# Values' products six slots behind the scores, and two tiles of the projection inside attention

## The chip, the cores and the metric

The kernel runs on the 8 NeuronCores of one Trainium2 chip, as one launch without exchange between cores. The time is the device time of the slowest core in microseconds. Each core has TensorE (PE; its weight loads are PEld), VectorE (DVE), ScalarE (ACT), GpSimd (POOL) and SyncE (SP, which here only issues DMAs). Each engine runs its own instruction list in order; semaphores tie the lists together.

## The reference

Two sequences of 512 rows with 1024 columns go through two decoder layers. Every sublayer ends in `x = layernorm(x + sublayer(x))`.

```
layer 0: attention    q, k, v = x @ w_attn.T (32 heads of 32), rotary q and k, causal softmax(q k / sqrt(32)) v
                      + gate * softmax(q ak / sqrt(1024)) av over 10 prefix rows, then @ w_proj.T
         cross        fake_quant(x) @ fake_quant(ctx), 8 bits with scale and zero point
         ffn          x @ W_base.T + b + a mixture of 4 low-rank experts chosen by a router
layer 1: attention with one key and value head and a linear bias; cross attention over ctx;
         a gated feed-forward with products of rounded 8-bit values
```

Four cores share a sequence. Layer 0 is computed by each of them for all 512 rows, layer 1 for the core's own 128 rows.

## The kernel before, in words

`stage_attention0` holds layer 0's attention, `stage_dense` the projection behind it, the quantised product and the feed-forward of layer 0, `stage_layer1` the rest. Between stages stands a barrier of all engines. The 512 rows are four tiles of 128 rows. Almost every product is done in three passes of 16-bit parts (high x high, high x low, low x high).

**Slots.** Attention goes over 8 groups of 4 heads. The order of its work is written out by hand as slots: every engine runs a loop `for s in range(SLOTS)` and does in slot s what belongs to it, so a slot is not a time but a place in each engine's list. A unit is one head and one tile of queries; there are 128, one for each slot from START = 16 on. Four units are a window (one tile of queries, four heads), 16 a round (one group). Within a round the tiles come in the order 0, 3, 2, 1, and causality makes their keys 128, 512, 384 and 256 long. A unit passes through the slots so: scores on TensorE, two units at once in each even slot (L333); bias and maximum on VectorE in the same slot (L529); two exponentials on ScalarE a slot later (L488, L489); the low part of the probabilities on VectorE two slots later (L70, `a_probs`); their transpose by a DMA that SP issues three slots later (L226); the values' products on TensorE ATTEND = 7 slots later (L265 to L267, `attend`).

A window's result is normalised in VectorE's slot 11 after the window's first (L540 to L545), turned on TensorE in slot 12 (L406), copied by ScalarE to `yT_h` in slot 13 (L505) and split by VectorE to `yT_l` in slot 14, which raises `yt_lo`. The values' products of a window go to bank `OB[w % 2]`, so its first unit waits until the window two before has been split:

```
def attend(u):
    g, w, j = u // ROUND, u // G, u % G
    if j == 0:
        wait(pe, yt_lo, w - 1)
    pe.wait_ge(turned[u % RING], 16 * (u // RING + 1))
```

TensorE's order in a slot is: scores, `attend`, the prefix's product, six products of the next group's projection (L290), then the turning of y and smaller work. VectorE's order in a slot is: the low part of an earlier unit, the two maxima of the slot's scores, `normalise` (third slot after a window's first), the split of v, prefix work, the split of `yT_l` (in slots with s % 4 == 2), and the rest. The next group's projection exists up to slot 127. From slot 128 to 155 only scores, softmax and values of the last group and what follows them are left.

**Work moved into attention's end.** `context_sums` (L383) forms the column sums of the quantised context in banks LIN[0] and LIN[1], half h = 1 in slot 132 and h = 0 in slot 136. `project_out` (L394 to L396) does steps k = 0 to 6 of the eight of the output projection for tile 0 in slots 140 to 146, also in LIN[0] and LIN[1]; each step is six products of 512 columns. Rows of `x` are loaded into `m.x` by four DMAs at slot 125 (L259), behind a wait until GpSimd no longer needs that memory as the weights' staging.

**Dense.** The sequence is proj 0, 1, 2, quant 0, proj 3, quant 1, ffn 0, ... (`SEQ`). A projection of one tile is 48 products (L863), of which tile 0 has only the last six left. VectorE adds the rows of x (L1105), forms the layer norm (L732 to L748) with a root on GpSimd (L759), and the rows are turned (L875), rounded to 8 bits (L965, L1068, L1070) and so on. Ahead of the second tile VectorE prepares the router's constants (`counts`, up to L1049), which needs a logarithm from ScalarE (L981); ScalarE's list has three weight pieces (L951) ahead of that.

Of the kernel before, what the change touches and what calls it, by code (L numbers as in the profile page):

```python
# [24 lines left out]
P = 128  # L25
# [11 lines left out]
WS = 256.0  # L37
QS = HD ** -0.5
BIG = 3.0e38
EPS = 1e-5  # L40
# [38 lines left out]
def stage_attention0(nc, m, d):  # L79
    with ExitStack() as ctx:  # L80
# [7 lines left out]
        SLOTS = START + UNITS + 3 * G  # L88
        ORDER = (0, 3, 2, 1)
        EXP, LOW, TURN, ATTEND = 1, 2, 3, 7  # L90

# [96 lines left out]

        COLS_AT = {NG * ROUND + 8: 0, NG * ROUND + 4: 1}
        PROJ_AT = {NG * ROUND + 12 + k: k for k in range(KT - 1)}  # L190

# [19 lines left out]
        with nc.Block() as block:  # L211
            @block.sync
            def _(sp):
                def load_w(lg, n):

                    if lg:
                        sp.wait_ge(w_first, n + 1)
                    sp.dma_start(w_st[:, n * WK:(n + 1) * WK, :], d["w_attn"][lg, :, n * WK:(n + 1) * WK, :])\
                        .then_inc(w_in[n], 16)

                def turn_probs(u):

                    n = key_len(u)
                    sp.wait_ge(exp_lo, u + 1)
                    wait(sp, av_done, u - RING + 1)
                    sp.dma_start(probsT[:, u % RING, 0:2 * n].rearrange("p (c q) -> p c q", q=P), probs[:, u % RING, 0:2 * n], transpose=True)\  # L226
                        .then_inc(turned[u % RING], 16)

                def load_piece(n):
                    if n >= STAGING:  # L230
                        sp.wait_ge(p_done, 2 * (n - STAGING + 1))
                    src = d["ctx_rows"][:, n, :] if n < KT else d["w_proj"][:, n - KT, :]
                    sp.dma_start(p_st[n % STAGING], src).then_inc(p_in[n % STAGING], 16)
                for n, (t, k) in enumerate(XT):
                    if n < 4:
                        load_w(0, n)
                    sp.dma_start(x_at(n), d["xT"][:, t, k, :]).then_inc(xT_in[n], 16)
                for dst, src in ((m.ident, d["c_ident"]), (bias, d["c_mask"]), (bm, d["c_bm"])):
                    sp.dma_start(dst[:, :], src).then_inc(const_in, 16)
                sp.dma_start(pre[:, :, :], d["preT"]).then_inc(const_in, 16)  # L240
                sp.dma_start(cos[:, :, :, :], d["c_cos"]).then_inc(const_in, 16)
                sp.dma_start(sin[:, :, :, :], d["c_sin"]).then_inc(const_in, 16)
                sp.dma_start(gate[:, :], d["L0_attn_gating"].partition_broadcast(P)).then_inc(const_in, 16)
                for dst, src in ((m.q1_scale, d["L0_xattn_x1_scale"]), (m.q1_zp, d["L0_xattn_x1_zp"]),
                                 (m.q2_scale, d["L0_xattn_x2_scale"]), (m.q2_zp, d["L0_xattn_x2_zp"])):
                    sp.dma_start(dst[:, :], src.partition_broadcast(P)).then_inc(q_in, 16)
                for n in range(4):
                    load_w(1, n)
                for n in range(STAGING):
                    load_piece(n)  # L250
                for s in range(SLOTS):
                    if (u := unit(s, TURN)) is not None:
                        turn_probs(u)
                    if s in LOAD_AT:
                        load_piece(LOAD_AT[s])
                    if s == ROUND * NG - 3:
                        sp.wait_ge(w_lo, 4 * (NG - 2))
                        for t in range(TT):
                            sp.dma_start(m.x[:, t, :], d["x"][t * P:(t + 1) * P, :]).then_inc(x_in, 16)  # L259
                sp.wait_ge(x_in, 16 * TT)  # L260

            @block.tensor
            def _(pe):
# [88 lines left out]
                def prefix_scores(g):  # L352

                    if g + 1 < NG:
                        pe.wait_ge(lin_evac, 2 * (TT * (g + 1) + 1))
                        pe.wait_ge(v_lo, TT * (g + 1) + 1)
                    pe.wait_ge(z_step, g + 1)
                    pe.transpose(LIN[0][0:GP, AVT], avT[:, g % 2, :, :].rearrange("p g n -> p (g n)"), m.ident[:, :])\
# [16 lines left out]
                def context_sums(h):  # L375
                    if h:
                        pe.wait_ge(qkt_lo, 2 * NG)
                        pe.wait_ge(ones_done, 1)
                        pe.wait_ge(p_done, 2 * KT)
                    else:  # L380
                        pe.wait_ge(at_lo, NG)
                    for k in range(KT):
# [3 lines left out]

                def project_out(k):
                    if k == 0:
                        pe.wait_ge(col_done, 2)
                        pe.wait_ge(p_done, 2 * PIECES)  # L390
                    pe.wait_ge(yt_lo, TT * k + ORDER.index(0) + 1)
                    for h in range(2):
                        cols = slice(h * HALF, (h + 1) * HALF)
                        pe.matmul(LIN[h][:, :], m.yT_h[:, k, 0:P], m.s1h[:, k, cols], start=(k == 0), stop=False)  # L394
                        pe.matmul(LIN[h][:, :], m.yT_h[:, k, 0:P], m.s1l[:, k, cols], start=False, stop=False)
                        pe.matmul(LIN[h][:, :], m.yT_l[:, k, 0:P], m.s1h[:, k, cols], start=False, stop=False)  # L396

# [10 lines left out]
                for s in range(SLOTS):  # L408
# [20 lines left out]
                    if s in PROJ_AT:  # L429
                        project_out(PROJ_AT[s])  # L430
                    if (g := attending(s, PS_AT)) is not None:
# [5 lines left out]
            def _(act):  # L437
# [40 lines left out]
                for s in range(SLOTS):  # L478
# [31 lines left out]
                    if s - 2 in COLS_AT:  # L510
                        h = COLS_AT[s - 2]
                        act.wait_ge(col_ready, 2 - h)
                        act.activation(m.cols[:, h * HALF:(h + 1) * HALF], LIN[h][:, :], ACT.Copy, scale=m.q1_off[:, 0:1])\
                            .then_inc(col_done, 1)
# [251 lines left out]
def stage_dense(nc, m, d):  # L766
    with ExitStack() as ctx:
# [8 lines left out]
        NE, R, NACT = 16, 8, 4  # L776
        EX = NE * R + NE
        ln = Norm(ctx, sem, nc, "de")
        qaT = sb("qaT", [P, KT, T], BF16)
# [39 lines left out]
        FREE_FROM = -(-2 * (KT * EX + C) // C)  # L819
        ORDER = (*range(FREE_FROM, KT), *range(FREE_FROM))  # L820

# [8 lines left out]
        with nc.Block() as block:  # L830
            @block.sync
            def _(sp):
                def load_piece(n):
                    if n >= STAGING:
                        sp.wait_ge(p_done, n - STAGING + 1)
                    sp.dma_start(p_st[:, n % STAGING, :], d["w_base"][:, ORDER[n], :]).then_inc(p_in[n % STAGING], 16)
                sp.dma_start(active[:, :], d["L0_ffn_active"].partition_broadcast(P)).then_inc(consts, 16)
# [20 lines left out]
            def _(pe):  # L858
# [19 lines left out]
                for n, (layer, t) in enumerate(SEQ):  # L878
# [20 lines left out]
                    for h in range(2):  # L899
                        wait(pe, evac, 2 * (n - 2) + h + 1)  # L900
                        if layer == "proj":
                            three_passes(n, h, lambda k, low: (m.yT_l if low else m.yT_h)[:, k, at], m.s1h, m.s1l, True,
                                         0 if n else KT - 1).then_inc(mm_ready, 1)
                        elif layer == "quant":
# [29 lines left out]
                def turn_values(t):  # L934
                    pe.wait_ge(kvt_done, t + 1)
                    pe.transpose(VALUES[:, t * P:(t + 1) * P], m.kvT[:, t * P:(t + 1) * P], m.ident[:, :])

# [10 lines left out]
            def _(act):  # L948
                def piece(n):
                    act.wait_ge(p_in[n % STAGING], 16 * (n // STAGING + 1))  # L950
                    act.activation(w_h[:, ORDER[n], :], p_st[:, n % STAGING, :], ACT.Copy, scale=WS).then_inc(p_hi, 1)  # L951

                def rows_turned(n):
                    layer, t = SEQ[n]
                    act.wait_ge(ln.normed, n + 1)
                    if layer == "ffn":

                        act.activation(m.x[:, t, :], ln.rows[:, n % 2, :], ACT.Copy, scale=sel[:, t:t + 1]).then_inc(saved, 1)
                    else:
# [14 lines left out]
                def keys_values(t):  # L974
                    act.wait_ge(kvt_ready, t + 1)
                    act.activation(m.kvT[:, t * P:(t + 1) * P], KV[t % 2][:, 0:P], ACT.Copy).then_inc(kvt_done, 1)

# [27 lines left out]
            def _(dve):  # L1005
# [45 lines left out]
                def rows_turned(n):  # L1051
                    layer, t = SEQ[n]
                    for h in range(2):
                        if layer == "ffn":
# [4 lines left out]
                            if t == 0:  # L1059
                                dve.tensor_scalar(own, new, sel[:, 0:1], None, ALU.mult).then_inc(own_turned, 1)  # L1060
                            else:
                                dve.scalar_tensor_tensor(out=own, in0=new, scalar=sel[:, t:t + 1], in1=own,
                                                         op0=ALU.mult, op1=ALU.add).then_inc(own_turned, 1)
# [60 lines left out]
            def _(pool):  # L1124
# [7 lines left out]
                def piece(n):  # L1132
                    pool.wait_ge(p_hi, n + 1)
                    scaled_lo(w_l[:, ORDER[n], :], p_st[:, n % STAGING, :], w_h[:, ORDER[n], :], p_done)

# [37 lines left out]
def stage_layer1(nc, m, d, out):  # L1173
    with ExitStack() as ctx:
# [115 lines left out]
        with nc.Block() as block:  # L1290
# [35 lines left out]
            def _(pe):  # L1326
# [14 lines left out]

                pe.transpose(SC[1][:, (TT - 1) * P:], m.kvT[:, (TT - 1) * P:], m.ident[:, :]).then_inc(v_turned, 1)
                for g in range(NG):
# [567 lines left out]
```

## Time and profile before

| | us |
|---|---|
| median of 3 runs | 614.76 (614.33 to 616.79) |
| profiled execution, its own time | 617.05 |
| its span on the slowest core (core 7) | 615.0 |
| spans of the 8 cores | 597.1 to 615.0 |
| TensorE busy | 516.4 (84%) |
| VectorE busy | 444.3 (72%) |
| ScalarE busy | 339.5 (55%) |
| GpSimd busy | 280.6 (46%) |

All microseconds inside the trace count from the span's start on core 7. Attention's slots with projection run until about 254, its end until 300, the dense stage from 301 to about 438. In a timeline a row is the start, the duration, engine, line, operation, output<-inputs, shape, count of merged instructions, and in brackets the idle time of the engine just before it and what ended that. Matmuls are pipelined: a product's row is as long as its passage, while the next may start 0.22 us after it. "PEclk" is the granted clock, 1.00 for 2.4 GHz and 0.50 for 1.2 GHz.

### The profile page before, as it was taken

What the parts mean: (1) busy time and instruction counts of PE and PEld (TensorE: products, weight loads), DVE (VectorE), ACT (ScalarE), POOL (GpSimd) and SP (SyncE); (2) the same over time, 40 slices, a digit from 0 to 9 for tenths busy, and PEclk for the clock granted to TensorE, in tenths of its full rate; (3) what the DMA queues carried; (4) which work ended last, traced back from release to release, by engine and by line L of the source; (5) the groups of instructions that cost most, each with busy time, mean ns of one, the idle gap of its engine ahead of it and who ended that gap; (6) DMA issues with size and microseconds to landing.
All of it is one profiled execution on the core that took longest, in us unless ns stands there. A gap on an engine that the chain in (4) does not pass through costs nothing. (4 is left out here: it accounts for less than half of the span.)

```text
span 615.0 us, 13048 instructions; the slowest of 8 cores (597.1 to 615.0 us)
## 1 busy us (share of the span) xinstructions
PE 516.4 (84%) x4748; PEld 313.0 (51%) x4748; DVE 444.3 (72%) x1106; ACT 339.5 (55%) x806; POOL 280.6 (46%) x340
## 2 busy tenths in 40 slices
PE   4668999999999999779798799989979597888652
PEld 1333656565656465534343455555856374884220
DVE  3448989898989888565358887786358496785665
ACT  4347979797878877555062322221259593756110
POOL 0446777796868672300068721213347470316200
PEclk9796999999999999978798989999989799889956
DMA  8654989999979674936172540000389912469200
GB/s 249 201 171 116 185 174 170 189 166 185 190 165 183 145 109 81 209 69 103 20 280 68 182 178 2 1 2 0 129 286 282 280 54 99 177 206 223 51 1 34
DMA packets 101552, 86.29 MB, mean 140 GB/s; under 512 B 90096, under 2 KB 91504, under 8 KB 99952
## 3 DMA queue, kind: packets, MB, share of 16 engines
q1 hardware_dynamic: 99024, 72.60, 48.5%
q0 software_dynamic: 2464, 12.85, 8.5%
q8 instruction: 38, 0.62, 0.5%
q14 instruction: 26, 0.21, 0.1%
HBM read 66.29 MB, written 0.52 MB: 109 GB/s over the span
## 5 line engine op out<-in xcount | busy, mean ns | idle before, releaser
L290 PE MATMUL bank<-a_w_h,xT 128*128 128x384 f16 x512 | 150.2, 338 | 15.4 <-DVE a_w_l L70 7.8
L488 ACT ACTIVATE a_probs<-bank,a_nmax 128x128 f16<-128x128 f32 (+3 forms) x128 | 68.6, 536 | 35.7 <-DVE a_nmax L529 30.1
L290 PE MATMUL bank<-a_w_l,xT 128*128 128x384 f16 x256 | 86.6, 338 | 0.0
L290 PEld LDWEIGHTS bank<-a_w_h,xT 128*128 128x128 f16 x512 | 51.1, 100 | 50.5 <-issue 10.5
L529 DVE CUSTOM_DVE_ANT_0 bank<-bank,a_bias 128x128 f32<-128x128 f32 (+3 forms) x128 | 60.4, 510 | 22.0 <-PE bank L333 18.7
L489 ACT ACTIVATE bank<-bank,a_nmax 128x128 f32<-128x128 f32 (+3 forms) x128 | 65.4, 511 | 0.0
L70 DVE SCALAR_TENSOR_TENSOR a_probs<-bank,a_probs 128x128 f16<-128x128 f32 (+3 forms) x128 | 61.1, 481 | 4.2 <-ACT bank L489 3.8
L674 POOL TENSOR_TENSOR a_t<-a_qk,a_cos 128x256 f32<-128x256 f32 x32 | 25.9, 808 | 71.6 <-ACT a_qk L452 52.1
L265 PE MATMUL bank<-a_v_h,a_probsT 128*128 128x32 f16 x320 | 38.0, 180 | 8.4 <-DMA a_probsT<-a_probs 4.4
L265 PEld LDWEIGHTS bank<-a_v_h,a_probsT 128*128 128x128 f16 x320 | 27.3, 97 | 30.0 <-issue 16.3
L656 POOL TENSOR_TENSOR a_w_l<-x,a_w_h 128x768 f16<-128x768 f32 x24 | 39.4, 1642 | 2.0
L863 PE MATMUL bank<-de_w_h,xT 128*128 128x512 f16 x128 | 39.4, 379 | 0.0
L266 PE MATMUL bank<-a_v_l,a_probsT 128*128 128x32 f16 x320 | 36.9, 177 | 0.0
L267 PE MATMUL bank<-a_v_h,a_probsT 128*128 128x32 f16 x320 | 36.9, 177 | 0.0
L759 POOL TENSOR_TENSOR de_rstd<-de_ve,de_half 128x1 f32<-128x1 f32 x12 | 6.6, 550 | 64.0 <-DVE de_ve L740 64.0
L863 PE MATMUL bank<-s,yT_h 128*128 128x512 f16 x100 | 31.6, 399 | 3.4 <-PEq L65 2.3
L678 POOL TENSOR_TENSOR a_t<-a_qk,a_sin 128x128 f32<-128x128 f32 x64 | 33.5, 543 | 0.0
L290 PEld LDWEIGHTS bank<-a_w_l,xT 128*128 128x128 f16 x256 | 25.6, 100 | 10.3 <-issue 2.0
L446 ACT ACTIVATE a_w_h<-x 128x768 f16<-128x768 f32 x32 | 27.1, 846 | 6.1 <-DMA x<-in_w_attn 6.0
L70 DVE SCALAR_TENSOR_TENSOR l_pT_l<-bank,l_pT_h 128x512 f16<-128x512 f32 x32 | 22.1, 689 | 11.4 <-ACT l_pT_h L1504 11.1
L1362 PE MATMUL bank<-ident,l_probs 128*128 128x128 f32 x128 | 21.5, 294 | 7.9 <-issue 6.5
L489 ACT ACTIVATION_READ_ACCUMULATOR bank<-bank,a_nmax 128x1 f32 x128 | 28.1, 220 | 0.0
(315 smaller groups left out, 1500.7 us busy)
## 6 DMA issues: line engine op xcount, KB each, us to landing
x<-in_w_attn POOLq DMA_DIRECT2D x24, 384.0 KB, 4.9
de_p_st<-in_w_base SPq DMA_DIRECT2D x8, 512.0 KB, 3.9
s<-in_w_q SPq DMA_DIRECT2D x1, 4096.0 KB, 15.6
l_s<-in_w_xq SPq DMA_DIRECT2D x4, 1024.0 KB, 10.1
l_s<-in_w_o SPq DMA_DIRECT2D x1, 4096.0 KB, 16.3
s<-in_w_xk SPq DMA_DIRECT2D x1, 4096.0 KB, 30.0
l_s<-in_ctxT SPq DMA_DIRECT2D x1, 4096.0 KB, 13.7
x<-in_w_attn SPq DMA_DIRECT2D x8, 384.0 KB, 8.6
```

Of the source, the lines that this page charges most:

```text
L70: return eng.scalar_tensor_tensor(out=out, in0=src, scalar=scale, in1=hi, op0=ALU.mult, op1=ALU.subtract)
L265: pe.matmul(out, lh, rh, start=start, stop=False)
L266: pe.matmul(out, lh, rl, start=False, stop=False)
L267: return pe.matmul(out, ll, rh, start=False, stop=stop)
L290: mm = pe.matmul(LIN[i % 2][:, 0:QKV], m.xT[:, i, k, int(p == 2), :], (w_l if p == 1 else w_h)[:, lg % 2, k, :], start=(n == 0), stop=(n = ...
L446: act.activation(w_h[:, lg % 2, at, :], w_st[:, at, :], ACT.Copy, scale=WS).then_inc(w_hi, 1)
L488: act.activation(probs[:, u % RING, 0:n], SC[u % 4][:, 0:n], ACT.Exp, bias=shift, scale=-1.0).then_inc(exp_hi, 1)
L489: act.activation(SC[u % 4][:, 0:n], SC[u % 4][:, 0:n], ACT.Exp, bias=shift, scale=-1.0, accum_out=tot[:, w % (2 * TT), 0, u % G:u % G + 1] ...
L529: dve.tensor_tensor_reduce(SC[u % 4][:, 0:n], SC[u % 4][:, 0:n], bias[:, T - n:T], -1.0, BIG, ALU.add, ALU.min, nmax[:, u % RING:u % RING ...
L656: pool.tensor_tensor(w_l[:, lg % 2, at, :], w_st[:, at, :], w_h[:, lg % 2, at, :], ALU.subtract).then_inc(w_lo, 1)
L678: pool.tensor_tensor(o2[:, :, :, z * h:(z + 1) * h], src[:, :, :, (1 - z) * h:(2 - z) * h], sn, ALU.mult).then_inc(rope_part, 1)
L863: mm = pe.matmul(bank(n, h)[:, :], lhs(k, int(z == 2)), (rhs_l if z == 1 else rhs_h)[:, k, halves(h)], start=(i == 0), stop=(last and i == ...
```

## The change

ATTEND becomes 6: TensorE does the values' products of a unit one slot earlier in its list. The column sums move to slots 128 (h = 0) and 132 (h = 1), and the last group's prefix scores wait for the first of them, since both use LIN[0]. The projection's steps for tile 0 move to slots 137, 139, 141, 143, 145, 146 and 147, and seven steps for the second tile of the sequence, tile 3, are added in slots 148 to 154, in the banks of the scores. The four loads of x go out one by one in slots 112, 116, 120 and 124, the first of them into memory that was never staging. The dense stage takes the tiles in attention's order 0, 3, 2, 1, so `m.x[:, n]` holds the rows of tile ORDER[n] and slices go through `tile(t)`; its second projection has only the last six products left.

```
-        ORDER = (0, 3, 2, 1)
-        EXP, LOW, TURN, ATTEND = 1, 2, 3, 7
+        EXP, LOW, TURN, ATTEND = 1, 2, 3, 6
...
-        COLS_AT = {NG * ROUND + 8: 0, NG * ROUND + 4: 1}
-        PROJ_AT = {NG * ROUND + 12 + k: k for k in range(KT - 1)}
+        COLS_AT = {NG * ROUND: 0, NG * ROUND + 4: 1}
+        PROJ_AT = {NG * ROUND + at: (0, k) for k, at in enumerate((9, 11, 13, 15, 17, 18, 19))} | \
+            {NG * ROUND + 20 + k: (1, k) for k in range(KT - 1)}
+        X_AT = {(NG - 1) * ROUND + G * n: (TT - 1, 0, 1, 2)[n] for n in range(TT)}
...
-                    if s == ROUND * NG - 3:
-                        sp.wait_ge(w_lo, 4 * (NG - 2))
-                        for t in range(TT):
-                            sp.dma_start(m.x[:, t, :], d["x"][t * P:(t + 1) * P, :]).then_inc(x_in, 16)
+                    if s in X_AT:
+                        n = X_AT[s]
+                        if n < TT - 1:
+                            sp.wait_ge(w_lo, 4 * (NG - 2))
+                        sp.dma_start(m.x[:, n, :], d["x"][ORDER[n] * P:(ORDER[n] + 1) * P, :]).then_inc(x_in, 16)
...
                     if g + 1 < NG:
                         pe.wait_ge(lin_evac, 2 * (TT * (g + 1) + 1))
                         pe.wait_ge(v_lo, TT * (g + 1) + 1)
+                    else:
+                        pe.wait_ge(col_done, 1)
...
                 def context_sums(h):
                     if h:
                         pe.wait_ge(qkt_lo, 2 * NG)
+                    else:
                         pe.wait_ge(ones_done, 1)
                         pe.wait_ge(p_done, 2 * KT)
-                    else:
-                        pe.wait_ge(at_lo, NG)
+                        pe.wait_ge(z_sum, NG)
...
-                def project_out(k):
-                    if k == 0:
+                def project_out(n, k):
+                    if n == 0 and k == 0:
                         pe.wait_ge(col_done, 2)
+                        pe.wait_ge(at_lo, NG)
                         pe.wait_ge(p_done, 2 * PIECES)
-                    pe.wait_ge(yt_lo, TT * k + ORDER.index(0) + 1)
+                    if n == 1 and k == 0:
+                        pe.wait_ge(exp_lo, UNITS - 2)
+                    pe.wait_ge(yt_lo, TT * k + n + 1)
+                    at = slice(ORDER[n] * P, (ORDER[n] + 1) * P)
                     for h in range(2):
                         cols = slice(h * HALF, (h + 1) * HALF)
+                        out = m.ps[2 * n + h][:, :]
+                        pe.matmul(out, m.yT_h[:, k, at], m.s1h[:, k, cols], start=(k == 0), stop=False)
...
-                            three_passes(n, h, lambda k, low: (m.yT_l if low else m.yT_h)[:, k, at], m.s1h, m.s1l, True,
-                                         0 if n else KT - 1).then_inc(mm_ready, 1)
+                            three_passes(n, h, lambda k, low: (m.yT_l if low else m.yT_h)[:, k, tile(t)], m.s1h, m.s1l, True,
+                                         0 if n > 1 else KT - 1).then_inc(mm_ready, 1)
```

## Rows read from the trace of the kernel before

**Rows 1.** Busy time by engine, six stretches of one round each, 75 to 251 us.
```profile
sum 176.00, PE 170.50 PEld 101.31 DVE 154.92 ACT 144.25 POOL 124.95; mean PE 28.42 PEld 16.89 DVE 25.82 ACT 24.04 POOL 20.83
```

**Rows 2.** Timeline of a slot with 512 keys and the one after.
```profile
207.28 0.38 PE L333 MATMUL bank<-a_qkT_h,a_qkT_l 32*128 32x512 f16 x2
...
207.59 0.19 PE L265 MATMUL bank<-a_v_h,a_probsT 128*128 128x32 f16 x1
...
208.49 0.73 DVE L529 CUSTOM_DVE_ANT_0 bank<-bank,a_bias 128x512 f32<-128x512 f32 x1
...
209.14 0.29 DVE L70 SCALAR_TENSOR_TENSOR yT_l<-bank,yT_h 128x128 f16<-128x128 f32 x1
...
209.49 0.19 PE L265 MATMUL bank<-a_v_h,a_probsT 128*128 128x32 f16 x1 [0.16 <-DVE yT_l L70]
```

**Rows 3.** Timeline, the same two instructions with 384, 256 and 128 keys.
```profile
214.84 0.19 PE L265 MATMUL bank<-a_v_h,a_probsT 128*128 128x32 f16 x1
...
216.12 0.28 DVE L70 SCALAR_TENSOR_TENSOR yT_l<-bank,yT_h 128x128 f16<-128x128 f32 x1
...
222.22 0.19 PE L265 MATMUL bank<-a_v_h,a_probsT 128*128 128x32 f16 x1
...
223.24 0.28 DVE L70 SCALAR_TENSOR_TENSOR yT_l<-bank,yT_h 128x128 f16<-128x128 f32 x1
...
228.73 0.19 PE L265 MATMUL bank<-a_v_h,a_probsT 128*128 128x32 f16 x1
...
229.49 0.29 DVE L70 SCALAR_TENSOR_TENSOR yT_l<-bank,yT_h 128x128 f16<-128x128 f32 x1
```

**Rows 4.** By tile, who waited for yT, 60 to 250 us (us, times).
```profile
  PE bank L265: 1.2, 7
```

**Rows 5.** End of attention: busy time and clock of two stretches, then timeline.
```profile
254.60:287.70 33.10, 23.44 (x207) 11.50 (x206) 18.93 (x66) 17.86 (x53) 2.96 (x8) 0.74 0.68 134
287.70:300.00 12.30, 10.28 (x118) 5.88 (x117) 5.64 (x23) 2.58 (x9) 0.00 (x0) 0.98 0.23 46
...
249.61 3.43 SPq L259 DMA_DIRECT2D x<-in_x  x4
...
260.54 0.21 PE L265 MATMUL bank<-a_v_h,a_probsT 128*128 128x32 f16 x1 [3.84 <-DMA a_probsT<-a_probs]
...
265.93 3.36 PE L383 MATMUL bank<-qb,ones 128*128 128x512 bf16 x8
```

**Rows 6.** Two idle times of TensorE (timeline) and the clock of the stretches.
```profile
328.88 1.09 PE L875 MATMUL bank<-ident,de_rows 128*128 128x128 f32 x8 [1.82 <-DVE de_rows L748]
...
330.30:333.70 3.40, 3.40 (x10) 1.20 (x9) 3.05 (x3) 0.95 (x2) 3.32 (x3) 0.51 0.00 0
...
411.81 0.39 PE L922 MATMUL bank<-de_bT_h,de_zT_h 128*128 128x512 f16 x1 [1.54 <-DVE de_zT_l L70]
...
400.00:420.00 20.00, 18.46 (x112) 10.28 (x111) 17.03 (x33) 4.94 (x10) 5.76 (x4) 1.00 0.00 1
```

**Rows 7.** Timeline of a projection step in attention's end.
```profile
295.73 0.38 PE L394 MATMUL bank<-s,yT_h 128*128 128x512 f16 x1
...
296.16 0.38 PE L396 MATMUL bank<-s,yT_l 128*128 128x512 f16 x1
```

**Rows 8.** Timeline of the dense stage up to the second tile's evacuation.
```profile
311.15 1.06 ACT L951 ACTIVATE de_w_h<-de_p_st 128x1024 f16<-128x1024 f32 x1 [11.50 <-DMA de_p_st<-in_w_base]
...
315.44 0.38 PE L863 MATMUL bank<-s,yT_l 128*128 128x512 f16 x1
...
316.05 0.21 ACT L981 ACTIVATE de_prior<-de_prior 128x16 f32<-128x16 f32 x1
...
316.38 0.22 DVE L1049 TENSOR_TENSOR de_lp<-de_msk,de_prior 128x16 f32<-128x16 f32 x1 [4.23 <-ACT de_prior L981]
...
323.73 1.27 DVE L1105 SCALAR_TENSOR_TENSOR de_sums<-bank,x 128x512 f32<-128x512 f32 x2
```

**Rows 9.** The transposes of the probabilities, all 128, from issue to landing.
```profile
DMA to landing us min/median/max: 2.3/3.5/8.0
```

## Predicted, before the changed kernel ran

> **What bounds the kernel now.** I read the stretches by engine first, then TensorE's waits, then the timeline of single slots, and last the two places the change moves work between: the end of attention and the start of the dense stage. The reader is to see this. Attention's six rounds from 75 to 251 us last 176 us; TensorE is busy for 170.5 of them, VectorE for 154.9, ScalarE for 144.3 [rows 1]. So TensorE's own program order sets the pace there: it has about 5.5 us without work in 24 windows, 0.23 us each. Whatever is put in front of its next instruction is paid in full, unless it takes the place of one of those small waits.
>
> The slot's inside shows how close the other engines follow. TensorE issues a pair of scores, then at once the next unit's values products, then its share of the next group's projection. VectorE can begin the pair's bias and maximum only when the scores are there, does two of them, and then, in the third slot of each window, splits `yT_l` of the window three back. With 512 keys the last scores start at 207.28, the values products at 207.59, and `yT_l` ends at 209.14 + 0.29 = 209.43 [rows 2].
>
> The end of attention is not bound like this: from 254.6 to 287.7 TensorE is busy for 23.4 of 33.1 us, VectorE 18.9, ScalarE 17.9, at a granted clock of 0.74 [rows 5].
>
> **The change part by part.** *Values' products six slots behind.* Unit 4w, the first of window w, may not start before `yt_lo` reaches w - 1, because its bank is that of window w - 2. VectorE raises that count in slot START + 4w + 6. With ATTEND = 7 TensorE asks for it in slot START + 4w + 7, one slot later. With 6 it asks in the same slot, directly behind the two scores. The count comes only after VectorE has done both maxima of those very scores. So an instruction that waited for next to nothing (1.2 us in 7 waits between 60 and 250 us [rows 4]) now waits for a chain that starts at the scores just issued: scores, maximum, maximum, split, values products. TensorE keeps its order; behind the waiting product stand the rest of the values products, six projection products, the next slot's and the next pair of scores, and for these wait VectorE, ScalarE and GpSimd.
>
> The price of one wait is the end of `yT_l` less the start that the values products have now, and 0.06 us for the semaphore (the wait that exists: `yT_l` ends at 209.43, the product starts at 209.49 [rows 2]). By the keys of the scores in the slot:
> 512 keys: 209.43 - 207.59 + 0.06 = 1.90 us [rows 2];
> 384 keys: 216.40 - 214.84 + 0.06 = 1.62;
> 256 keys: 223.52 - 222.22 + 0.06 = 1.36;
> 128 keys: 229.78 - 228.73 + 0.06 = 1.11 [rows 3].
> `yt_lo` of windows 0 to 24 falls into the slots up to 126, where the projection still runs: six slots each with 512, 384 and 128 keys, seven with 256. 6 x 1.90 + 6 x 1.62 + 7 x 1.36 + 6 x 1.11 = 37.3 us. The waits on `yT_l` of now, 1.2 us, go away: +36.1 us. Can the chain be shorter? Its first link begins when the scores are done, its others run back to back; I see nothing to take out. The bounds: 36.1 less the idle 5.5 us if all of that is absorbed, 31; above, 37.3.
>
> *The clock.* A longer idle of TensorE may cost granted clock. Two rows bracket it: after 1.82 us of idle the clock stood at 0.51 from 330.3 to 333.7; an idle of 1.54 us lies in a stretch of 1.00 [rows 6]. With 512 keys the last pair of scores is done at 207.28 + 0.38 = 207.66 and the values products would start at 209.49, an idle of 1.83 us [rows 2]; with fewer keys it is shorter as the price is, by 0.28 us and more, so 1.55 at most. Only the six of 512 keys are like the idle behind which it fell. Half the clock for 3.4 us costs 1.7 us of products; I take three falls, 5 us. Ends: nothing, and all 25, 42 us. The Trainium skill, "TensorE: Matmul & The Clock Gate", section "A second HAM failure mode: psum-queue depth-cycling", says that short idles between groups of matmuls, if frequent, make the clock swing, and that the loss is the warming up again between bursts. No stretch of the rounds shows it so far: [rows 1] ran at 1.00. By that rule every one of the 25 would fall, and the term would be 42 us instead of 5.
>
> *The row loads of x.* Four loads of 512 KB go out together at 249.61, and the transposes of the probabilities queue behind them: one values product waits 3.84 us for a transpose at 260.54 [rows 5]. In the change one load goes out every fourth slot from 112 on, ahead of it on SP's queue at most one load's issue. That wait goes. The transposes take 3.5 us to land, 8.0 at most [rows 9]; from the split of a unit to its products lie four slots of 29.3 / 16 = 1.8 us and one new wait, about 8.7 us, so I cost the loads' overlap and the slot less at nothing; without that cover each late transpose costs TensorE a microsecond or two, four loads, up to 6 us.
>
> *The column sums.* The eight products took 3.36 us at half clock [rows 5], because TensorE had been idle; the same columns at full clock take half. Both sets now lie at slots 128 and 132, soon after the projection: -3.4 us for the two. Their new waits (`z_sum` of the slot before, `col_done` two slots before the prefix scores, `at_lo` two slots before the first projection) have their release a slot or more ahead: nothing, or 0.6 us each if VectorE or ScalarE lags.
> Up to the last scores this makes -3.84 - 3.4 = -7.2 us. Ends: nothing, if the loop of maximum, exponential and split sets the pace anyway; -14, if the stretch shrinks to VectorE's 18.9 busy us [rows 5].
>
> *The second tile's projection.* Behind the last scores (287.7) stand now 12.3 us to the end, five of them projections of the first tile. In the change eleven groups of six products stand there (k = 3 to 6 of the first tile, 0 to 6 of the second). Six at full clock take 6 x 0.215 = 1.29 us (from the first product of a step to the third are 0.43 us [rows 7]), eleven 14.2. The rest of TensorE's work in the stretch is what is there now: up to the last values products 9.7 us less 5 x 1.29, 3.2 us, and the transpose of y, 0.3. 17.7 us against 12.3: +5.4 us. Ends: 0, if more of the eleven slip in ahead of the last scores' chain, and +10 at a partly halved clock.
>
> *The dense stage.* The second tile saves 42 products there, 42 x 0.215 = 9.0 us of TensorE. Nobody waits for them: they end at 315.8, yet VectorE takes the tile at 323.73. Ahead of it on VectorE stand `de_lp` at 316.38, which waits 4.23 us for ScalarE's logarithm (316.05), which is behind three weight pieces that wait 11.5 us for their DMA, and then the first tile's rounding [rows 8]. None of these waits for TensorE. From there on VectorE is the late one. Saving 0; ends: 0 and -9. The other tile order renames slices and moves nothing in time, and TensorE's full clock at the first dense product ends in the same wait for the logarithm.
>
> **Sum** against the profiled execution's own 617.05 us (span 615.0): 36.1 + 5 - 7.2 + 5.4 + 0 = +39.3 us, so 656.4. That execution is 2.3 us above the median of 614.76; on the median it is 654 us, 6% slower.
>
> **The rivals.** *The clock falls at many of the new waits.* For: the idle of 1.83 us that each round gets is like the one that fell. Against: three quarters of the new idles are no longer than about the 1.54 us that held. If the 12 with 384 and 512 keys fall, 20 us instead of 5: 669; all 25: 691.
> *Slower, but by less:* the tail shrinks to VectorE's work (-14), the dense stage gives its 9 us after all and the clock holds. 654 - 7 - 9 - 5 = 633. For: the tail's TensorE is idle for a third; against: [rows 8].
> *Not slower:* TensorE is not the pace of the rounds; its busy time has modelled ends, and if VectorE and ScalarE (88 and 82% busy) in truth pace them, the new wait fills time that was lost anyhow. Then -7.2 + 5.4 leave 613 us, with the dense saving 604. It decides from 1.1 to 1.9 us of free time in every window; the rows show 0.23. That is its weakness.
> *The products don't come earlier* (the transposes are late, so six behind is as good as seven): then waits on DMA stand where I put those on `yT_l`, which takes nothing off, as the later of the two counts; it is inside the first forecast.
>
> **How the numbers follow.** Forecast, 643 to 665: 0.58. Clock: 0.18. Slower by less: 0.16. Not slower: 0.08, of which half lies within 0.5% (some 3 us, what a measurement of this kernel can tell from no change). The range leaves out the last and the upper part of the clock's: 634 to 681 us. Faster 0.04, same 0.04, slower 0.92.
>
> **What would show it.** Right: the rounds grow from 29.3 to about 35.5 us, and the list of TensorE's waits has some 25 to 30 waits of L265 on `yT_l`, 1.0 to 1.9 us each; the start of dense to its `kvT` is unchanged; the wait of 3.84 us on the transpose is gone; eleven groups of projection stand behind the last scores. Wrong: rounds below 32 us, or no such waits; a granted clock under 0.9 in the rounds (first rival); VectorE taking the second tile in dense before some 320 us on the scale of now (the dense saving is real).

## The result, and the profile after

The changed kernel took 666.97 us (median of four executions, 661.63 to 691.29), the kernel before 615.27 beside it: ratio 1.083, 95% interval 1.078 to 1.088. It is slower, inside the range of 634 to 681, 13 us above the 654 forecast and 2 us above the likeliest case's own range. In the execution at 691.29 us one die's cores ran at a granted clock of 0.83 to 0.87, the others at 0.90 to 0.92; the ratios here and below leave such executions out, the medians do not. The profiled execution took 667.87 us; core 4 was its slowest, with a span of 665.8.

Stretches of attention on core 4, one line for each round from the second on (us: window, length, then busy time and count of TensorE, weight load, VectorE, ScalarE, GpSimd; granted clock, DMA share, GB/s):

```profile
82.50:117.00 34.50, 28.35 (x339) 17.32 (x337) 26.94 (x90) 25.29 (x73) 22.40 (x32) 1.00 0.78 152
117.00:155.00 38.00, 31.85 (x346) 18.91 (x343) 26.15 (x87) 25.23 (x74) 23.50 (x33) 0.91 0.70 142
...
230.30:266.50 36.20, 30.05 (x339) 18.17 (x337) 25.62 (x85) 24.83 (x73) 21.14 (x29) 0.95 0.56 101
...
sum 216.70, PE 179.46 PEld 107.71 DVE 151.57 ACT 143.68 POOL 122.04; mean PE 29.91 PEld 17.95 DVE 25.26 ACT 23.95 POOL 20.34
```

Against [rows 1] the six stretches grew from 176.0 to 216.7 us, and two things did it, both on TensorE. TensorE's idle time went from 176.0 - 170.5 = 5.5 to 216.7 - 179.5 = 37.2 us: +31.7. Its busy time went from 170.5 to 179.5: +9.0, with the clock at 0.91 in three of the six. VectorE and ScalarE were busy no longer than before (151.6 and 143.7 us against 154.9 and 144.3), so it is TensorE that was stretched.

The list of waits from 40 to 300 us (total us, times, longest) names the new one, where [rows 4] had 1.2 us in 7:

```profile
PE bank L268 <- DVE yT_l L71: 36.4, 25, 1.8
```

A slot with 512 keys in the timeline, to lay beside [rows 2]:

```profile
202.04 0.39 PE L336 MATMUL bank<-a_qkT_h 32*128 32x512 f16 x2
...
203.69 0.73 DVE L539 CUSTOM_DVE_ANT_0 bank<-bank,a_bias 128x512 f32<-128x512 f32 x1
...
204.34 0.28 DVE L71 SCALAR_TENSOR_TENSOR yT_l<-bank,yT_h 128x128 f16<-128x128 f32 x1
...
204.68 0.19 PE L268 MATMUL bank<-a_v_h,a_probsT 128*128 128x32 f16 x1 [1.82 <-DVE yT_l L71]
```

Scores, both maxima, split, values products: the chain of the prediction. With 384 and 128 keys the idle is 1.56 and 1.04 us, with 256 it is 1.29 (one of the six in these rounds: 1.64; a seventh, ahead of them: 1.85).

The end of attention, in two stretches like those of [rows 5]; then three of the waits in it and the second set of column sums (timeline); then the projection's groups behind the last scores (groups by line: count, busy us and mean ns):

```profile
299.20:330.10 30.90, 24.09 (x208) 11.40 (x206) 18.90 (x65) 17.40 (x52) 2.28 (x4) 0.72 0.40 74
330.10:349.50 19.40, 17.08 (x135) 8.75 (x135) 5.63 (x23) 2.58 (x9) 0.00 (x0) 1.00 0.17 33
```
```profile
303.08 0.19 PE L268 MATMUL bank<-a_v_h,a_probsT 128*128 128x32 f16 x1 [1.04 <-DVE yT_l L71]
...
307.69 3.19 PE L388 MATMUL bank<-qb,ones 128*128 128x512 bf16 x7 [0.22 <-issue]
...
314.96 0.19 PE L268 MATMUL bank<-a_v_h,a_probsT 128*128 128x32 f16 x1 [2.10 <-DVE yT_l L71]
...
323.28 0.21 PE L268 MATMUL bank<-a_v_h,a_probsT 128*128 128x32 f16 x1 [1.55 <-DVE yT_l L71]
```
```profile
L404 PE MATMUL bank<-s,yT_h 128*128 128x512 f16 x22 | 8.3, 378 | 0.0
```

The DMA wait of 3.84 us is gone. 22 first products are the eleven groups that the prediction put behind the last scores. The second column sum still ran at half the clock, and three waits on `yT_l` (4.7 us) stand before the last scores.

In dense, TensorE's waits on `de_rows`, the rows that VectorE has normalised, show where its spared products went (of before, slowest core, 303 to 437 us; of after, 349.5 to 492):

```profile
PE bank L875 <- DVE de_rows L748: 2.1, 2, 1.8
```
```profile
PE bank L886 <- DVE de_rows L758: 17.7, 3, 14.8
```

The whole as a sum, slowest core of each profile, marks read from the timelines (the first maximum of a slot; the first dense evacuation, which is VectorE's first read of a finished projection; the last `kvT`, the dense stage's last output):

| stretch | before | after | difference | predicted |
|---|---|---|---|---|
| start to slot 16 | 38.4 | 41.1 | +2.7 | 0 |
| slots 16 to 128 | 216.8 | 258.1 | +41.3 | +41.1 |
| slots 128 to 142 | 33.2 | 30.9 | -2.3 | -7.2 |
| slot 142 to the first dense evacuation | 14.7 | 20.7 | +6.0 | +5.4 |
| dense, to the last `kvT` | 134.2 | 140.9 | +6.7 | 0 |
| the rest | 177.7 | 174.1 | -3.6 | 0 |

The first and the last line are scatter between cores: over all eight, the start takes 36.5 to 40.0 us before and 36.1 to 41.1 after, the rest 166.8 to 177.7 and 166.7 to 174.1.

### The profile page after: what moved, and what is told of

The parts are those of the page before. It is cut to its first block and busy times, and to the rows that moved or that the text cites. A ratio compares the mean times of both kernels' runs of the same rounds, so it can differ in the third digit from the quotient of the medians.

```text
span 665.8 us, 13044 instructions; the slowest of 8 cores (641.6 to 665.8 us)
## 1 busy us (share of the span) xinstructions
PE 527.2 (79%) x4741; PEld 318.6 (48%) x4748; DVE 448.5 (67%) x1106; ACT 339.1 (51%) x806; POOL 280.0 (42%) x340
## 5 line engine op out<-in xcount | busy, mean ns | idle before, releaser
L293 PE MATMUL bank<-a_w_h,xT 128*128 128x384 f16 x512 | 158.3, 355 | 16.2 <-DVE a_w_l L71 10.4
L293 PE MATMUL bank<-a_w_l,xT 128*128 128x384 f16 x256 | 90.8, 355 | 0.0
L498 ACT ACTIVATE a_probs<-bank,a_nmax 128x128 f16<-128x128 f32 (+3 forms) x128 | 68.4, 534 | 28.5 <-DVE a_nmax L539 28.4
L293 PEld LDWEIGHTS bank<-a_w_h,xT 128*128 128x128 f16 x512 | 52.8, 103 | 54.9 <-issue 15.1
L684 POOL TENSOR_TENSOR a_t<-a_qk,a_cos 128x256 f32<-128x256 f32 x32 | 24.3, 760 | 103.2 <-ACT a_qk L462 81.9
L886 PE MATMUL bank<-ident,de_rows 128*128 128x128 f32 x96 | 14.4, 299 | 21.6 <-DVE de_rows L758 17.7
L467 ACT ACTIVATE a_qkT_h<-bank 128x512 f16<-128x512 f32 x16 | 9.6, 597 | 41.4 <-PE bank L320 41.3
L269 PEld LDWEIGHTS bank<-a_v_l,a_probsT 128*128 128x128 f16 x320 | 27.5, 98 | 1.5
## 6 DMA issues: line engine op xcount, KB each, us to landing
l_s<-in_w_o SPq DMA_DIRECT2D x1, 4096.0 KB, 17.7
```

The source lines that it names most:

```text
L269: pe.matmul(out, lh, rl, start=False, stop=False)
L293: mm = pe.matmul(LIN[i % 2][:, 0:QKV], m.xT[:, i, k, int(p == 2), :], (w_l if p == 1 else w_h)[:, lg % 2, k, :], start=(n == 0), stop=(n = ...
L498: act.activation(probs[:, u % RING, 0:n], SC[u % 4][:, 0:n], ACT.Exp, bias=shift, scale=-1.0).then_inc(exp_hi, 1)
```

## The experiments

Theory: the wait on `yT_l`, made by ATTEND = 6, is the loss. Rivals: the tail and the second tile lose it, or six slots behind is itself too early for the transposes. "Six rounds" below means slots 32 to 128 (units 16 to 112), one value for each of the eight cores: 176.8 to 177.3 us before, 217.1 to 221.7 after. A "fall" is a stretch in which the granted clock stands at about half.

**Seven slots behind again.**

```diff
-        EXP, LOW, TURN, ATTEND = 1, 2, 3, 6
+        EXP, LOW, TURN, ATTEND = 1, 2, 3, 7
```

> The change with ATTEND back at 7, all else of it kept. My theory (the new wait on yT_l, asked for in the slot in which VectorE has two maxima ahead of it, is the whole loss): the rounds go back to about 29.4 us and the waits on yT_l of 1 us and more are gone; the end of attention keeps its second tile's projection (+6 us against the kernel before) and loses the wait on the transposes, the dense stage gains nothing; 612 to 622 us. Rival (the other parts of the change slow the rounds or the dense stage too, for instance through the loads of x or the order of the tiles): over 630 us. Rival (the dense stage's 9 us are real): under 608 us.

619.31 us, ratio 1.0085 (1.0047 to 1.0124); six rounds 176.7 to 177.6. One round, and the wait over all six:

```profile
108.80:137.90 29.10, 28.19 (x335) 16.75 (x333) 26.00 (x87) 24.65 (x72) 23.53 (x32) 1.00 0.99 178
```
```profile
PE bank L268 <- DVE yT_l L71: 0.9, 6, 0.2
```

One digit gives back 48 of the 52 us, and the rounds have no fall on any core, as before the change. What is left of the change costs about 1%.

**Six slots alone**, on the kernel before (the same digit, the other way).

> The kernel before with ATTEND = 6 and nothing else. Theory: it alone makes the loss, 36 us of waits and 5 to 12 us of clock in the rounds, 655 to 668 us, rounds of 34.5 to 38 us. Rival (the loss comes from the parts together): under 640 us.

659.63 us, 1.073 (1.067 to 1.079); six rounds 214.2 to 225.8. Its cores 3 and 1 take wait and clock apart, as they had 4 and 12 falls in the six rounds, 3.4 us each:

```profile
73.00:287.20 214.20, 176.89 (x2027) 107.28 (x2028) 153.95 (x514) 145.47 (x425) 124.53 (x179) 0.97 0.68 134
```
```profile
77.70:303.40 225.70, 188.42 (x2026) 111.89 (x2024) 153.03 (x514) 145.38 (x425) 124.61 (x179) 0.91 0.66 132
```

Idle is 37.3 us on both. The 11.5 us between them are busy time, for eight more falls: 1.44 us a fall.

**The split ahead of the maxima**, ATTEND = 6. In the third slot VectorE makes `yT_l` ahead of the two maxima, behind the low part of the probabilities.

```diff
+                    if j == 2 and (w := window(s, 3)) is not None:
+                        ... (the split of yT_l)
                     if j % 2 == 0 and (u := unit(s, 0)) is not None:
                         biased_scores(u)
                         biased_scores(u + 1)
...
-                    if j == 2 and (w := window(s, 3)) is not None:
-                        ... (the split of yT_l)
```

> The change with ATTEND = 6 kept, and one move on VectorE: the split of yT_l stands ahead of the slot's two maxima instead of behind them. Theory (what costs is the place of the split behind maxima that need the scores just issued): the wait shrinks to what the low part of the probabilities leaves, some 0.3 us a window, rounds of 29.5 to 31 us, 615 to 628 us. Rival (six slots are too few for the values products whatever VectorE's order, because the transposes land late or the bank is not free): rounds stay above 33 us, over 645 us.

620.21 us, 1.0016 (0.9956 to 1.0076); six rounds 177.8 to 184.7, on six cores under 180. On core 4:

```profile
78.00:256.30 178.30, 170.66 (x2011) 103.65 (x2010) 153.82 (x513) 143.79 (x424) 125.78 (x178) 1.00 0.92 167
```
```profile
PE bank L268 <- DVE yT_l L71: 3.1, 9, 0.8
PE bank L336 <- DVE a_qkT_l L71: 1.4, 5, 0.3
PE bank L268 <- DMA a_probsT<-a_probs: 1.4, 3, 0.6
```

So six slots is not too early: the transposes make 1.4 us of waits here. The margin is thin, though: on cores 0 and 1 (184.7 and 180.9 us) they make 4.4 and 3.9, and core 0 has one fall. What cost the 47 us was the place of a 0.28 us split on VectorE, behind two maxima whose scores TensorE had just made.

**Other work in front of the wait**, ATTEND = 6. In the third slot six projection products go ahead of the values products.

```diff
-                    if (u := unit(s, ATTEND)) is not None:
+                    if j != 2 and (u := unit(s, ATTEND)) is not None:
                         attend(u)
...
                         project(lg, s % ROUND // G, j * SHARE, (j + 1) * SHARE)
+                    if j == 2 and (u := unit(s, ATTEND)) is not None:
+                        attend(u)
```

> The change with ATTEND = 6 kept, and one move on TensorE: in the third slot of each window the six projection products stand ahead of the values products, so that they run while VectorE does the two maxima. Theory (the wait is a fixed chain from the scores, so 0.97 us of work in it comes off each): remaining waits 0.93, 0.65, 0.39 and 0.14 us by 512, 384, 256 and 128 keys, 13 us for 25 of them against 37, the clock holds, 628 to 640 us. Rival (the loss is mostly the clock): close to 620 us as soon as the idles are under 1 us, with rounds of 30 us. Rival (the loss is not this wait): no change, 660 us and more.

635.04 us, 1.030 (1.022 to 1.038); six rounds 184.4 to 184.9 on six cores, without a fall; 189.4 and 190.5 on two with one. Core 6:

```profile
79.20:263.60 184.40, 172.83 (x2010) 101.85 (x2008) 152.06 (x514) 144.20 (x424) 124.53 (x179) 1.00 0.84 162
```
```profile
PE bank L268 <- DVE yT_l L71: 8.9, 18, 0.7
```

Some 1 us of TensorE's work beside the chain takes up most of the wait: idle is 11.6 us instead of 37.2, and the clock holds. Of the 3%, some 18 us, the rounds are 7 and the stretch from slot 142 to dense 6. The rest I can't place; the slowest two cores' dense stage took 149.7 us, at a granted clock of 0.80 where the other six had 0.94 to 0.96 and 132.8 to 139.4 us.

**The second tile left in dense**, ATTEND = 7 (PROJ_AT without its second half, all 24 k-passes of the second tile in dense).

```diff
-            {NG * ROUND + 20 + k: (1, k) for k in range(KT - 1)}
...
-                                         0 if n > 1 else KT - 1).then_inc(mm_ready, 1)
+                                         0 if n else KT - 1).then_inc(mm_ready, 1)
```

> The change with ATTEND = 7, and the second tile's projection left where it was, in the dense stage (48 products there, none of them in attention's slots 148 to 154). Theory (the 42 products cost 6 us behind the last scores and save nothing in the dense stage, which waits for the logarithm and VectorE): attention ends some 6 us earlier than with both tiles, the time from the dense stage's first DMA to its last kvT stays at 133 to 137 us, 610 to 615 us. Rival (the dense saving of 9 us is real): 3 us slower than with both tiles, 620 to 624 us.

615.62 us, 0.9986 (0.9928 to 1.0045). Slot 142 to dense is some 14 us again; dense, with the 42 products back in it, took 131.7 to 139.6 us, against 132.7 to 136.7 without them (ATTEND = 7, both tiles). The transfer costs 6 us ahead of dense and returns none that shows.

**The logarithm first.** ScalarE takes it ahead of the three weight pieces, both tiles, ATTEND = 7.

```diff
-                    if n == COUNTS_AT:
+                    if n == COUNTS_AT - 1:
                         act.wait_ge(set_step, 1)
```

> The change with ATTEND = 7 and both tiles' projection in attention, and one move on ScalarE in the dense stage: the logarithm of the router's prior stands ahead of the first three weight pieces, not behind them. Theory (VectorE's second tile waits for that logarithm, not for TensorE): VectorE takes the second tile 3 to 6 us earlier and the stage is as much shorter, 613 to 617 us. Rival (what paces the stage is the weights' DMA and the pieces themselves, so the feed-forward starts no earlier): no change, 619 us.

619.46 us, 0.9992 (0.9928 to 1.0056). On core 1, rows from the timelines of three engines:

```profile
304.08 0.22 ACT L992 ACTIVATE de_prior<-de_prior 128x16 f32<-128x16 f32 x1 [4.24 <-DVE de_prior L1049]
...
306.81 2.15 POOL L1141 TENSOR_TENSOR de_w_l<-de_p_st,de_w_h 128x1024 f16<-128x1024 f32 x1
...
307.00 1.99 DVE L1060 TENSOR_TENSOR de_lp<-de_msk,de_prior 128x16 f32<-128x16 f32 x1
...
310.28 2.19 DVE L1079 TENSOR_SCALAR de_clip<-de_affine 128x512 f32<-128x512 f32 x1 [1.28 <-ACT de_affine L976]
...
317.13 1.27 DVE L1116 SCALAR_TENSOR_TENSOR de_sums<-bank,x 128x512 f32<-128x512 f32 x2
```

The logarithm came 5.5 us after the stage's first DMA on this and four other cores, instead of 10.9 to 16.2 (ATTEND = 7, the logarithm in its old place), and the second tile still at 18.6. So the logarithm was not the pace. What is, shows here: the first tile's affine, the scaling ahead of its 8-bit rounding, stands behind the three pieces on ScalarE, and the roundings and small additions on VectorE are drawn out to about the length of GpSimd's operations beside them. An addition of 16 columns took 1.99 us and ended with GpSimd's subtraction.

**Logarithm first and one tile.** Both edits above.

> Both moves: one tile's projection in attention, ATTEND = 7, and the logarithm ahead of the weight pieces. Theory: the two gains add, since with 48 products the second tile is there some 14 us after the stage's start and VectorE comes for it at some 17: 606 to 611 us, faster than the kernel before. Rival (with the logarithm out of the way TensorE's 48 products are the next to be late, so that the second tile's early projection now pays): no faster than the log alone, 613 to 617 us.

610.76 us, 0.987 (0.974 to 0.9996), four executions. The interval ends just under 1, dense takes 131.8 to 136.7 us (cores 4 to 7) against 131.7 to 139.6 with the logarithm in its old place, and that kernel is at 0.9986. I don't count it as a shown gain.

**The four loads of x together** again, in slot 125, on the one before.

```diff
-                    if s in X_AT:
+                    if s == ROUND * NG - 3:
...
+                        for n in range(TT):
```

> The kernel of both moves with the four loads of x at slot 125 again, all at once, as in the kernel before. Theory (the four loads hold up the transposes, TensorE waits 4 us for one and then runs the column sums at half clock): the wait on the transposes of some 4 us is back, attention's slots 128 to 142 take 31 to 34 us instead of 28, 3 to 6 us slower than without. Rival (the wait is taken out of slack of VectorE's and ScalarE's loop there): within 1 us.

618.04 us, 1.0041 (0.9989 to 1.0093), 7 us above the one before. Slots 128 to 142 took 30.4 to 36.8 us instead of the 26.1 to 30.4 of the kernel that left the second tile in dense, whose attention is otherwise the same (means of the eight cores 33.6 and 28.4), and on core 0 the wait is back:

```profile
PE bank L266 <- DMA a_probsT<-a_probs: 5.0, 1, 5.0
```

**GpSimd out of the way** in dense (both tiles, logarithm first, ATTEND = 7). GpSimd makes the low half of only 16 of each weight piece's 1024 columns, and TensorE multiplies by the high half in its place, so this kernel leaves the low half of the dense weights out of its result.

```diff
-                            three_passes(n, h, lambda k, low: m.xT[:, t, k, low, :], w_h, w_l, False)
+                            three_passes(n, h, lambda k, low: m.xT[:, t, k, low, :], w_h, w_h, False)
...
+                    few = slice(0, 16)
-                    scaled_lo(w_l[:, PIECE_AT[n], :], p_st[:, n % STAGING, :], w_h[:, PIECE_AT[n], :], p_done)
+                    scaled_lo(w_l[:, PIECE_AT[n], few], p_st[:, n % STAGING, few], w_h[:, PIECE_AT[n], few], p_done)
```

> The change with ATTEND = 7 and the logarithm first; in dense GpSimd makes the low half of 16 of each weight piece's 1024 columns only, and TensorE takes the high half in its place, so the low part of the dense weights is left out of the result. With the logarithm first alone VectorE's second tile still came 18 to 19 us after the stage's first DMA. Theory: the roundings of the first tile (clip, qaT) take 6.8 us where GpSimd is splitting and 1.7 us where it is idle, so here they take under 2 us, the second tile comes at about 13.5 us, and dense ends some 5 us earlier (about 614 us in all). Rival: what paces them is only ScalarE's three weight pieces behind their DMA, ahead of the first tile's affine: then the second tile stays at 17 us or later.

609.54 us, 0.991 (0.987 to 0.995). Core 6:

```profile
305.91 0.17 DVE L1060 TENSOR_TENSOR de_lp<-de_msk,de_prior 128x16 f32<-128x16 f32 x1
309.82 0.43 DVE L1079 TENSOR_SCALAR de_clip<-de_affine 128x512 f32<-128x512 f32 x1 [3.74 <-ACT de_affine L976]
310.29 0.43 DVE L1081 TENSOR_SCALAR de_qaT<-de_clip 128x512 bf16<-128x512 f32 x1
```

The same operations at 0.17 and 0.43 us instead of 1.99 and 1.1 to 2.35; second tile at 13.0 to 13.7 us on the four cores where the first piece came on time (17.7 to 18.9 with the split whole), and dense 124.2 to 128.8 us instead of 132.7 to 139.1. GpSimd's split is a pace of this stage; the 3.74 us wait on the affine is the other.

**The weights later.** ScalarE takes the first three pieces behind the first tile's affine, GpSimd splits them, and the experts' weights, behind the second tile's root; logarithm first, ATTEND = 7. Three kernels: both tiles, one tile, one tile with ScalarE scaling each piece so that GpSimd only subtracts.

```diff
-        HI_AT = {0: range(0, 3), 2: range(3, 6), 4: range(6, 8)}
-        LO_AT = {0: range(0, 3), 1: range(3, 5), 2: range(5, 7), 3: range(7, 8)}
+        HI_AT = {2: range(0, 3), 3: range(3, 6), 4: range(6, 8)}
+        LO_AT = {1: range(0, 3), 2: range(3, 5), 3: range(5, 7), 4: range(7, 8)}
...
```

> The change with ATTEND = 7 and the logarithm first; in dense ScalarE takes the first three weight pieces only behind the first tile's affine, and GpSimd splits them behind the second tile's root, nothing left out. Theory: what kept VectorE from the second tile was those pieces (on ScalarE ahead of the affine, on GpSimd beside the roundings). Then the second tile comes at about 10 us instead of 18.6, and dense ends up to 8 us earlier: 612 us; the part that comes back depends on when GpSimd is done with all eight pieces (they gate the first ffn product). Rival, the products are needed in any case when the last piece is split: second tile early, end unchanged, 619.

> As the run before it, but the second tile's projection stays in dense (tail of attention 6 us shorter). Theory that the 42 products are hidden only as long as VectorE is kept from the tile: with the cover gone the second tile comes at 15 us, 5 us later than in the run before, and the two kernels come out within 3 us of one another, near 611. Rival, the products stay hidden: second tile at 10 to 11 us, and this one 6 us faster, 606.

> As the run before it, and ScalarE scales each dense weight piece in place (8 more activations of 1.06 us), so that GpSimd only subtracts (2.15 us a piece instead of 3.2). If GpSimd's split paces the weights and holds VectorE up, dense shortens by up to 8 us: 603 to 608. Rival, ScalarE becomes late by its 8.5 us: 611 to 618.

628.45, 624.88 and 620.87 us: 1.025 (1.018 to 1.031), 1.017 (1.009 to 1.024), 1.012 (1.007 to 1.016). None gains. The second tile came at 9.4 us in the first (on cores where the logarithm was on time) and at 16.5 in the second: with the cover gone, the 42 products are worth 7 us. But dense got longer, 147.4 to 151.9 us in the first and 150.6 to 152.0 in the second. TensorE on core 0, first kernel, and then the same wait in the second:

```profile
PE bank L886 <- DVE de_qaT L1081: 12.5, 1, 12.5
...
PE bank L907 <- POOL de_w_l L1141: 5.9, 1, 5.9
```
```profile
PE bank L906 <- POOL de_w_l L1140: 6.0, 1, 6.0
```

The first expert product waits for all eight pieces split, and in the first kernel GpSimd began to subtract the eighth 64 to 70 us after the stage's first DMA, against 45 to 51 with the logarithm first alone. The wait of 12.5 us ahead of it is GpSimd's too in the main: VectorE's layer norm waited 7.34 us for the root, which stood behind two splits. What the tile won early was lost there. The third kernel, with less on GpSimd, shortened dense to 144.6 to 148.5.

## Why it came out as forecast, and where the steps missed

*The new wait.* Its place, its 25 times and its 1.0 to 1.85 us are as predicted (36.4 us against 37.3). Missed: I charged it as 36.1 us of time. In the six rounds, which hold 24 of the 25 waits and 34.6 us of them, TensorE's idle grew by 31.7, as its other idles shrank from 5.5 to 2.6 us; with the first round it is 32.5. So the number lies near the lower end given, but 2.6 of the 5.5 us were not absorbed.

*The clock.* Too small. I took three falls of 1.7 us; core 4 had seven in the rounds (+9.0 us of busy time in the stretches above), the other cores six to nine. A fall costs 1.44 us. The reason given for three, that only the idle of 1.83 us is long enough, is false. The six rounds of the eight cores have 59 falls, and each begins within 2 us behind a wait on `yT_l`: 33 behind 384 keys' 1.56 us, 23 behind 256 keys' 1.29 or 1.64, only 3 behind the 512 keys' 1.82 or 1.83, and none behind 128 keys' 1.04, though every core has six waits of each kind there. One of 384 keys, from the stretches before and after it (columns as above):

```profile
172.40:175.80 3.40, 1.84 (x25) 0.89 (x23) 2.75 (x9) 2.35 (x7) 3.24 (x6) 1.00 0.89 169
175.80:179.20 3.40, 3.40 (x26) 2.26 (x25) 1.23 (x4) 1.08 (x3) 3.29 (x5) 0.53 0.84 132
```

What decides which idle is followed by a fall stays open. The two misses cancel: +41.1 predicted, +41.3 measured, of it 32.5 idle and 8.8 busy where 36.1 and 5 were forecast. That the stretch agrees is luck, and no proof of its terms.

*Up to the last scores*, -2.3 for -7.2. The wait on the DMA went, as the loads showed when put back (+5.2 us in the mean). But I counted the waits on `yT_l` only to window 24, and those behind it cost 4.7 us here; and I took both column sums to full clock, while the second still took 3.19 us. This is the largest mis-sized term that belongs to the change.

*Behind the last scores*, +6.0 for +5.4: eleven groups, as said.

*Dense*, 0. Leaving the 42 products in or out makes no difference that shows, and TensorE's wait on `de_rows` of 17.7 us (10.0 to 10.6 on cores 1, 3 and 5, against 0.2 on cores 0, 3 and 6 of before) says why: it sits idle until VectorE has the tile. That VectorE is the late one was right; the logarithm, which I gave as the reason, is not what holds it. The pace is the affine behind three weight pieces, and roundings that take 7.2 us beside GpSimd. The +6.7 us of core 4 are not in the sum: ScalarE began its first piece 11.7 us after the stage's first DMA, against 9.5 on the core before; cores of 138.8 to 139.6 us stand also in the kernel that leaves the second tile in dense. I read it as a late transfer, and no run ties it to the change.

Of the rivals, the clock's was the nearer one: it had 669 us for 12 falls, though the sign named for it, a clock under 0.9 in the rounds, did not come (0.93 to 0.95 by core). *Not slower*, with another engine than TensorE as the pace, fell with the first two experiments; *slower by less* fell with the dense saving that doesn't show; and late transposes as the true wait fell with the split ahead of the maxima.

## What to carry to other kernels

Before moving a consumer one slot earlier, look where its release stands in the other engine's program of the same slot: a 0.28 us split asked for behind two maxima cost 7% by itself, ahead of them nothing that shows, and its own engine was never the bound. Charge an added wait as the growth of idle time, and price the clock apart, by busy time. Work taken off an engine that waits for another turns into a longer wait; find what paces the late engine, and what that work will delay, before moving work to its front.

## What the runs showed of the hardware that I had not expected

Some of VectorE's operations on SBUF are drawn out to about the length of GpSimd's beside them: 1.99 us for an addition of 16 columns that takes 0.17 alone, 1.1 to 2.35 us for roundings of 0.43. Others are not: the evacuation of a bank (two halves) took 1.27 to 1.28 us in either case, and so did the layer norm's statistics, which read SBUF alone, with 0.67 to 0.69 us for 512 columns. The Trainium skill, "SBUF — State Buffer", section "SBUF: two separate sides", says that a VectorE instruction in a two-port mode, or with two inputs from SBUF while GpSimd reads SBUF, and a GpSimd instruction take one pair of ports by a lock that is held for the whole instruction, the loser standing still. The addition, which has two inputs from SBUF, agrees: it ends with GpSimd's subtraction, at 308.99 and 308.96 us.

The granted clock fell to 0.53 (about the lower level, 1.2 of 2.4 GHz) for 3.4 us behind idles as short as 1.29 us, and mostly not behind the longest. The Trainium skill, "TensorE: Matmul & The Clock Gate", section "A second HAM failure mode: psum-queue depth-cycling", says that frequent short idles between groups of matmuls make the clock swing. The trace agrees in kind; of the 24 idles of the six rounds on a core, six to nine were followed by a fall, not all.
